# Attention scores as plain fp32 matmuls on 64-row halves of the array, in place of high/low split products

### What is the reference?

```python
q = (x @ Wq).reshape(b, s, H, K)          # H = 8 heads, K = 64
k = (x @ Wk).reshape(b, s, H, K)
v = (x @ Wv).reshape(b, s, H, D)          # D = 128
scores = jnp.einsum('bqhk,bshk->hbqs', q, k) / np.sqrt(K)
scores = jnp.where(scores == 0, -1e9, scores)
att = jax.nn.softmax(scores, axis=-1)
o = jnp.einsum('hbqs,bshd->bqhd', att, v).reshape(b, s, H * D)
o = o @ Wo + bo
```

### What does the change do?

The keys are kept as plain fp32, two heads on the 128 rows (`KF`), and so are the queries (`QF`); the splits and crossings go. A pair of heads is computed together: the even head's matmul takes rows 0 to 63 of the array, the odd head's rows 64 to 127, alternating over the two column halves, into both slots. The scores move behind the transposes and values of every second step. The copies of the four key pairs are shared between ScalarE and VectorE, and the order of slot fills at an image's start changes a little.

```diff
     fills = [("keys", pair) for pair in range(H // 2)]
-    fills += [("values", 0), ("values", 1), ("scores", 0), ("scores", 1), ("values", 2), ("scores", 2), ("values", 3),
-              ("values", 4)]
-    fills += [("scores", g) for g in range(3, STEPS)]
+    fills += [("values", 0), ("values", 1), ("scores", 0), ("scores", 1), ("values", 2), ("values", 3), ("values", 4)]
+    fills += [("scores", g) for g in range(2, STEPS)]
...
-        KHL = sb("KHL", [P, H, SP], F32R)
-        QS = sb("QS", [P, 2, H, P], F32R)
-        QX = sb("QX", [P, 2, H, P], F32R)
+        KF = sb("KF", [P, H // 2, SP])
+        QF = sb("QF", [P, 2, H // 2, P])
...
 (ScalarE)
-                for h in range(H):
-                    n, slot, _ = FILL["keys", h // 2]
-                    half = slice(h % 2 * K, h % 2 * K + K)
+                for pair in range(0, H // 2, 2):
+                    n, slot, _ = FILL["keys", pair]
                     act.wait_ge(filled, at_fill + (n + 1))
-                    nc.scalar.activation(KHL[0:K, h, :], slots[slot][half, AT:AT + SP], ACT.Copy).then_inc(kh_done, 1)
-
-                def queries(t, par):
+                    nc.scalar.activation(KF[:, pair, :], slots[slot][:, AT:AT + SP], ACT.Copy).then_inc(free[slot], 1)
+
+                def queries(t):
                     act.wait_ge(q_psum, at_tile + (t + 2))
-                    nc.scalar.activation(QS[0:K, t % 2, par::2, :],
-                                         Q[K * par:K * par + K, :].rearrange("p (i m) -> p i m", m=P),
-                                         ACT.Copy).then_inc(q_hi, 1)
-                    act.wait_ge(q_hi, (at_tile + t) * 2 + (par + 1))
-                    nc.scalar.activation(QX[K:2 * K, t % 2, par::2, :], QS[0:K, t % 2, par::2, :].bitcast(F32),
-                                         ACT.Copy).then_inc(q_crossed_hi, 1)
+                    nc.scalar.activation(QF[:, t % 2, :, :].rearrange("p i m -> p (i m)"), Q[:, :], ACT.Copy)\
+                        .then_inc(q_evac, 1)
...
                 values(2)
+                values(4)
                 copy_scores(2)
                 exponentials(1)
-                values(4)
...
 (VectorE)
-                for h in range(H):
-                    ...
-                    last = nc.vector.tensor_tensor(KHL[K:2 * K, h, :], slots[slot][half, AT:AT + SP],
-                                                   KHL[0:K, h, :].bitcast(F32), ALU.subtract)
-                ...
-                def queries(t, par):
-                    dve.wait_ge(q_hi, (at_tile + t) * 2 + (par + 1))
-                    nc.vector.tensor_tensor(QS[K:2 * K, t % 2, par::2, :],
-                                            Q[K * par:K * par + K, :].rearrange("p (i m) -> p i m", m=P),
-                                            QS[0:K, t % 2, par::2, :].bitcast(F32), ALU.subtract).then_inc(q_lo, 1)
-                def cross_queries(t, par):
-                    dve.wait_ge(q_lo, (at_tile + t) * 2 + (par + 2))
-                    nc.vector.tensor_copy(QX[0:K, t % 2, par::2, :], QS[K:2 * K, t % 2, par::2, :])\
-                        .then_inc(q_crossed_lo, 1)
-                ...
+                for pair in range(1, H // 2, 2):
+                    n, slot, _ = FILL["keys", pair]
+                    dve.wait_ge(filled, at_fill + (n + 1))
+                    nc.vector.tensor_copy(KF[:, pair, :], slots[slot][:, AT:AT + SP]).then_inc(free[slot], 1)
...
 (TensorE)
                 def scores(g):
                     t, h = divmod(g, H)
-                    to = slot_for("scores", g)
+                    both = [slot_for("scores", g + n) for n in range(2)]
                     if h == 0:
-                        pe.wait_ge(q_crossed_hi, (at_tile + t) * 2 + 2)
-                        pe.wait_ge(q_crossed_lo, (at_tile + t) * 2 + 2)
+                        pe.wait_ge(q_evac, at_tile + (t + 2))
                     for a, c in ((0, FIRST), (FIRST, SP)):
-                        for part, query in enumerate((QS, QX)):
-                            last = nc.tensor.matmul(to[:, AT + a:AT + c], query[:, t % 2, h, :], KHL[:, h, a:c],
-                                                    start=(part == 0), stop=(part == 1))
-                    last.then_inc(filled, 1)
+                        for n, to in enumerate(both):
+                            rows = slice(n * K, n * K + K)
+                            last = nc.tensor.matmul(to[:, AT + a:AT + c], QF[rows, t % 2, h // 2, :],
+                                                    KF[rows, h // 2, a:c], start=True, stop=True)
+                            if c == SP:
+                                last.then_inc(filled, 1)
...
                 for g in range(STEPS):
                     if g % H == QSTEP and g // H + 1 < NT:
                         queries(g // H + 1)
-                    if g + LEAD < STEPS:
-                        scores(g + LEAD)
                     if g >= 1:
                         turn(g - 1)
                     if g >= 2:
                         values(g - 2)
+                    if g % 2 == 1 and g + LEAD < STEPS:
+                        scores(g + LEAD)
```

More of the change, by code:

```diff
@@ L224, in early_fusion_kernel @@
         free = [sem(f"free{s}") for s in range(NSLOTS)]
-        kh_done = sem("kh_done")
         q_psum = sem("q_psum")
-        q_hi = sem("q_hi")
-        q_lo = sem("q_lo")
-        q_crossed_hi, q_crossed_lo = sem("q_crossed_hi"), sem("q_crossed_lo")
+        q_evac = sem("q_evac")
         z_done = sem("z_done")
@@ L385, in _ @@
                 at_slot = [act.snap(b * n) for n in PER_SLOT]
-                for h in range(H):
-                    n, slot, _ = FILL["keys", h // 2]
-                    half = slice(h % 2 * K, h % 2 * K + K)
+                for pair in range(0, H // 2, 2):
+                    n, slot, _ = FILL["keys", pair]
                     act.wait_ge(filled, at_fill + (n + 1))
-                    nc.scalar.activation(KHL[0:K, h, :], slots[slot][half, AT:AT + SP], ACT.Copy).then_inc(kh_done, 1)
-                def queries(t, par):
+                    nc.scalar.activation(KF[:, pair, :], slots[slot][:, AT:AT + SP], ACT.Copy).then_inc(free[slot], 1)
+                def queries(t):
                     act.wait_ge(q_psum, at_tile + (t + 2))
-                    nc.scalar.activation(QS[0:K, t % 2, par::2, :],
-                                         Q[K * par:K * par + K, :].rearrange("p (i m) -> p i m", m=P),
-                                         ACT.Copy).then_inc(q_hi, 1)
-                    act.wait_ge(q_hi, (at_tile + t) * 2 + (par + 1))
-                    nc.scalar.activation(QX[K:2 * K, t % 2, par::2, :], QS[0:K, t % 2, par::2, :].bitcast(F32),
-                                         ACT.Copy).then_inc(q_crossed_hi, 1)
-                queries(0, 0)
-                queries(0, 1)
+                    nc.scalar.activation(QF[:, t % 2, :, :].rearrange("p i m -> p (i m)"), Q[:, :], ACT.Copy)\
+                        .then_inc(q_evac, 1)
+                queries(0)
                 def copy_scores(g):
@@ L447, in _ @@
                         evacuate(g - 1)
-                    if g % H in QSTEPS_ACT and g // H + 1 < NT:
-                        queries(g // H + 1, QSTEPS_ACT.index(g % H))
+                    if g % H == QSTEP and g // H + 1 < NT:
+                        queries(g // H + 1)
                     if g % H == 3:
@@ L454, in _ @@
                         act.wait_ge(pre_evac, 8 + B)
-                        act.wait_ge(q_lo, (at_tile + NT) * 2 + 1)
+                        act.wait_ge(q_evac, at_tile + (NT + 1))
                         nc.scalar.activation(xs[:, :], xT_all[:, bass.ds(b, 1), :].rearrange("p a n -> p (a n)"),
@@ L806, in _ @@
                 at_tile = dve.snap(b * NT)
-                at_head = dve.snap(b * H)
                 at_slot = [dve.snap(b * n) for n in PER_SLOT]
-                for h in range(H):
-                    _, slot, _ = FILL["keys", h // 2]
-                    half = slice(h % 2 * K, h % 2 * K + K)
-                    dve.wait_ge(kh_done, at_head + (h + 1))
-                    last = nc.vector.tensor_tensor(KHL[K:2 * K, h, :], slots[slot][half, AT:AT + SP],
-                                                   KHL[0:K, h, :].bitcast(F32), ALU.subtract)
-                    if h % 2 == 1:
-                        last.then_inc(free[slot], 1)
-                def queries(t, par):
-                    dve.wait_ge(q_hi, (at_tile + t) * 2 + (par + 1))
-                    nc.vector.tensor_tensor(QS[K:2 * K, t % 2, par::2, :],
-                                            Q[K * par:K * par + K, :].rearrange("p (i m) -> p i m", m=P),
-                                            QS[0:K, t % 2, par::2, :].bitcast(F32), ALU.subtract).then_inc(q_lo, 1)
-                def cross_queries(t, par):
-                    dve.wait_ge(q_lo, (at_tile + t) * 2 + (par + 2))
```

(20 more changed lines are left out.)

### What did one profiled run look like?

How to read it: one execution, slowest core, us unless ns; L and a number is a source line. 1 busy time by engine, 2 the same in 40 slices (tenths; PEclk the granted TensorE clock), 3 DMA queues, 4 the chain that set the end, 5 groups by cost and what they waited for, 6 DMA issues and landing times.

```text
span 691.0 us, 14939 instructions
## 1 busy us (share of the span) xinstructions
PE 570.1 (83%) x4067; PEld 513.6 (74%) x4068; DVE 499.1 (72%) x1473; ACT 425.8 (62%) x876; POOL 285.4 (41%) x433
## 2 busy tenths in 40 slices
PE   3994988988878998988798998878898997548894
PEld 2982588988855888988478888864898897447783
DVE  0518788889747898876678898847888897455662
ACT  3113688777547788864587788537877786224551
POOL 3103044565411654565025654540455654523333
PEclk9557999999999999999999999999999999768998
DMA  9639990000000000000000000000000000021000
GB/s 254 142 106 291 274 201 1 2 5 5 2 8 1 5 1 3 7 4 7 2 1 6 4 1 6 5 8 1 2 5 4 5 2 5 8 75 45 20 24 9
DMA packets 35189, 26.96 MB, mean 39 GB/s; under 512 B 2389, under 2 KB 31807, under 8 KB 34972
## 3 DMA queue, kind: packets, MB, share of 16 engines
q1 hardware_dynamic: 30620, 21.58, 12.8%
q0 software_dynamic: 1792, 3.02, 1.4%
q10 hardware_dynamic: 2688, 1.32, 0.9%
HBM read 12.90 MB, written 13.74 MB: 39 GB/s over the span
## 4 chain that ended last, share of the span: by engine, by line
issue 31%; PE 24%; DVE 17%; POOL 14%; ACT 4%; DMA 3%; DVEq 2%; SPq 2%; POOLq 1%; ACTq 0%
POOL pn L603 7%; PE O L1160 7%; PE PT L1150 4%; PE SL L1133 3%; DVE zero_mark L849 3%; DMA h_row<-in_txt_dram 2%; POOL stat L555 2%; PE SL L1179 2%; PE SL L1225 2%; DVE score L856 2%; PE O L1235 2%; PE SL L1169 2%; PE Q L1120 2%; POOL spread L552 1%; DVE QS L822 1%
## 5 line engine op out<-in xcount | busy, mean ns | idle before, releaser
L603 POOL TENSOR_SCALAR pn<-prob,rden 128x577 f32<-128x577 f32 x160 | 129.2, 808 | 261.2 <-DVE rden L840 235.8
L1160 PE MATMUL O<-V,pT 128*128 128x128 f32 (+1 forms) x1600 | 210.4, 279 | 7.4 <-DVE y_row L723 7.4
L1160 PEld LDWEIGHTS O<-V,pT 128*128 128x128 f32 (+1 forms) x1600 | 195.4, 195 | 11.6 <-issue 10.8
L856 DVE CUSTOM_DVE_ANT_0 score<-score,zero_mark 128x577 f32<-128x577 f32 x160 | 134.3, 839 | 12.3 <-DVE zero_mark L849 9.3
L419 ACT ACTIVATE prob<-score,rmax 128x577 f32<-128x577 f32 x160 | 123.9, 774 | 20.3 <-DVE rmax L856 19.2
L1150 PE MATMUL PT<-ident,pn 128*128 128x128 f32 (+1 forms) x800 | 118.7, 280 | 17.6 <-POOL pn L603 17.6
L412 ACT ACTIVATE score<-SL 128x577 f32<-128x577 f32 x160 | 104.5, 653 | 19.1 <-PE SL L1133 5.9
L1150 PEld LDWEIGHTS PT<-ident,pn 128*128 128x128 f32 (+1 forms) x800 | 92.9, 144 | 23.3 <-POOL pn L603 22.8
L1133 PE MATMUL SL<-KHL,QS 128*128 128x290 f32 x320 | 105.3, 343 | 4.4 <-ACT score L412 1.7
L426 ACT ACTIVATE pT<-PT 128x640 f32<-128x640 f32 x80 | 56.2, 703 | 67.4 <-PE PT L1150 65.9
L849 DVE TENSOR_SCALAR zero_mark<-score 128x577 f32<-128x577 f32 x160 | 91.5, 572 | 6.2 <-ACT score L412 4.7
(11 more groups left out here) (169 smaller groups left out, 817.7 us busy)
## 6 DMA issues: line engine op xcount, KB each, us to landing
rows_by_expert<-blank SPq DMA_DIRECT2D x8, 1254.0 KB, 13.9
stage<-in_x_dram SPq DMA_DIRECT2D x12, 196.0 KB
stage<-in_L_ffn_W_dram SPq DMA_DIRECT2D x1, 2048.0 KB, 8.8
stage<-in_L_tok_W_dram SPq DMA_DIRECT2D x1, 1176.0 KB, 5.8
V<-rows_by_expert SPq DMA_DIRECT2D x17, 66.0 KB, 1.8
h_row<-in_txt_dram ACTq DMA_DIRECT2D x4, 256.0 KB, 13.8
V<-in_L_attn_Wv_dram SPq DMA_DIRECT2D x1, 512.0 KB, 7.1
V<-in_L_attn_Wo_dram SPq DMA_DIRECT2D x1, 512.0 KB, 12.8
```

The source lines that it names most:

```text
L603: nc.gpsimd.tensor_scalar(pn[:, g % 2, 0:S], prob[:, g % 2, :], rden[:, g % 2:g % 2 + 1], 1.0, ALU.mult, ALU.mult).then_inc(p_normed, 1)
L856: nc.vector.tensor_tensor_reduce(score[:, g % 2, :], score[:, g % 2, :], zero_mark[:, :], -(K ** -0.5), 3e38, ALU.add, ALU.min, rmax[:, g ...
L1160: last = nc.tensor.matmul(O[:, 0:D], pT[0:n, g % 2, t * P:(t + 1) * P], Vt[0:n, t, h * D:(h + 1) * D], start=(h == 0 and t == 0), stop=(h ...
```

### What were the times without the change?

| what | us |
|---|---|
| median of 3 runs | 690.16 (686.61 to 691.28) |
| span of the profiled execution | 691.0 |
| TensorE matmul busy | 570.1 (83%) |
| TensorE weight load busy | 513.6 (74%) |
| VectorE busy | 499.1 (72%) |
| ScalarE busy | 425.8 (62%) |
| GpSimd busy | 285.4 (41%) |

### What was expected?

The prediction took TensorE to set the pace in the attention loop. Its terms summed as -8 - 12 - 10 + 8 = -22 us, giving 668 us, range 640 to 720 us.

### What happened to the run time?

Change in run time: +1.5%.

The kernel became slower: 701.6 us (700.72 to 703.12) against 690.72 us beside it, a ratio of 1.0152 (95% interval 1.0109 to 1.0196). The profiled execution took 699.0 us.

A forecast was written before the change was run, and what follows sets the result against it.

The forecast's parts named there:

- -8 us for the matmuls: Attention loop's score matmuls on TensorE: halves overlapping, about 0.1 us less per pair, 8 us over 80 pairs.
- -12 us for the lighter VectorE: Splitting work gone from VectorE, 44 us in all; a quarter counted, some 12 us, since TensorE already fills the loop.
- -10 us for the starts of images: Image starts: TensorE's split waits (0.83 and 0.44 us) vanish, as much again in copies; 2.5 us, four times.
- +8 us for the pairs: Scores in pairs behind both slots; every second transpose has only the value product covering its evacuation; 0.1 us per pair.
- 0.97 us at best: Eight score instructions per pair on TensorE, about 0.24 us each, if the two 64-row halves run side by side.
- 1.24 us as the old price of two heads: TensorE's old score time: 0.62 us per head from first score matmul to first transpose behind it.
- The rival named in the prediction: Score halves do not overlap: 0.7 us more per pair, 56 us, less 22 us, about 724 us; slower overall: 0.27.

### Why was the prediction wrong?

Forecast was a faster kernel, 668 us with a range of 640 to 720, from four terms: -8 us for the matmuls, -12 us for the lighter VectorE and -10 us for the starts of images, +8 us for the pairs. Measured: 701.6 us, 1.5% slower (ratio 1.0152). The time lies in the range, but on the other side.

**The main cause**: the score products were moved into pairs on half rows, and the two parts of that cost 30 us, while the work that fell away was worth 18. With the lighter preparation alone (keys and queries copied once and not split; matmuls and order as before) the kernel took 670.3 us. With the order in pairs added (two heads at once into both slots, behind the transposes and values), it took 688.5 us. With the halves added to that, it is the change's 701.6 us.

**The lighter preparation was sized right.** The -22 us (-12 and -10) measured -18. VectorE lost 63 us of work and ScalarE 58, and only 18 came back, as the forecast had argued: VectorE does not set the pace. TensorE does not set it alone either: when the change's half-row matmuls took one pass in place of two, 0.61 us less of TensorE for each of 80 pairs, 49 us, the kernel came down by only some 12 us, to 689.0.

**The pairs were mis-sized**: +8 us forecast, +18 us measured. The forecast charged only the cover of a transpose's evacuation. At the start of each image the first pair waits for both slots, that is for the copies of two value tiles, 1.39 us for the second; the fifth transpose came 3 us later than in the old order, and with the first four heads issued singly, in the old order of fills, these 3 us were gone. The other losses are in the steps. The distance from one head's transpose to the next, by the head's number in its tile of eight heads, from the traces (means over images 2 to 4 from the ninth head on, us; the rows are the kernel before and the three just named):

| kernel | 0 | 1 | 2 | 3 | 4 | 5 | 6 | 7 | sum |
|---|---|---|---|---|---|---|---|---|---|
| before | 2.78 | 2.76 | 2.23 | 2.10 | 3.47 | 2.16 | 2.76 | 3.57 | 21.82 |
| preparation, old order | 2.40 | 2.23 | 2.32 | 2.14 | 3.24 | 2.16 | 2.75 | 3.58 | 20.82 |
| preparation, pairs, old matmuls | 3.06 | 2.08 | 2.76 | 1.72 | 3.32 | 1.89 | 3.20 | 3.29 | 21.31 |
| the change | 3.36 | 2.08 | 2.96 | 1.77 | 3.14 | 1.86 | 3.39 | 3.21 | 21.78 |

All scores of a pair fall into the even distances. The odd ones get shorter, but by less than half a microsecond: 1.72 us is about what a transpose (0.55 us) and a value product (1.1 us) take, and the distance at head 7 stays above 3.2 us in all four. In the old order one head's scores, some 0.54 us, lay in that long distance; without them it is only 0.29 us shorter, so about half of them was hidden there, and in pairs they land at head 6 and lengthen it by 0.45 us. That the waits at heads 4 and 7 belong to the routing work of GpSimd and VectorE is argued from the order of the kernel; no run took that work away.

Part of the 18 us is not shown to belong to the pairs at all. The pairs' run also has a longer turn from one image to the next, 7.5 us in place of 5.8, with TensorE idle for 3.1 to 4.3 us ahead of the first key matmul and not 2.4 to 2.9; the three turns make 3.7 us. Behind it TensorE had the lower of its two clock levels, 1.2 GHz, for 6.8 us and not for 3.4. Around the start of the third image, first the run with the old order, then that with the pairs, then the change (stretch us, its length, TensorE's busy us, granted clock, DMA):

```profile
323.60:327.00 3.40, 3.40 (x8) 0.50 0.02 5
```

```profile
329.00:335.80 6.80, 5.75 (x12) 0.50 0.01 2
```

```profile
334.80:341.60 6.80, 5.33 (x11) 0.50 0.01 2
```

What the low clock costs is seen within one kernel: in that with half rows at one pass, in the same order, it lasted 6.8 us at the second image and 3.4 us at the third, and the first score came 12.9 and 11.3 us behind the first key matmul. In the pairs' run it came 12.7 us behind it, in the old order 9.7. So of the 3 us at an image's start the order explains about 2 and the clock about 1 (an estimate from these four times).

**The matmuls had the wrong sign**: -8 us forecast, +12 measured. The step that failed is not the overlap but a term that the forecast put at nothing, the price of going into half rows and out again. The forecast took eight instructions side by side for 0.97 us at best, 1.2 us if only neighbouring ones overlap; the trace shows the two halves starting together, 6 to 7 ns apart in nearly every couple, and 0.84 us from the first to the last of eight starts. With the same plain fp32 on all 128 rows, at the same array time and in the same order (half of the scores left out), the scores added 0.98 us per pair to TensorE's stream; on half rows they add 1.26. The difference, 0.29 us from the unrounded medians, lies in the way in (0.203 us in place of 0.110), in the first instructions (0.35 us in place of 0.25 to the next start) and in the way out (0.33 us, where an instruction takes 0.24). The old matmuls in pairs add 1.07 us. So the array time fell by the 0.1 us that the forecast had counted, and entry and exit turned it into 0.2 us more, 16 us over 80 pairs, of which 12 to 13 were measured. The forecast's 1.24 us as the old price of two heads was too high by the 0.09 us per head which the value matmul ahead of it already pays.

The run on all 128 rows took 688.0 us, a ratio of 0.9927 against 1.0152, as it should if entry and exit are the cost. It is not the whole of the 13.6 us: in the profiled executions 4.7 us of the 11.7 us between the two lie in the three turns, which are short in this run, and it issues six instructions for a pair and not eight. The comparison with the old matmuls in pairs is nearly free of the first of these, as both have the long turns: there 10.7 of 12.9 us lie within the images.

This bears on two statements of the Trainium skill, "TensorEngine Tiling (Array Packing)". Under Key Properties it says that tiles work independently and in parallel; the trace agrees, with starts 6 to 7 ns apart. It also says there that changing the tiling mode drains TensorE; the trace agrees in that entry and exit cost more than the instructions, together about 0.29 us per pair more than with full rows, but it does not show that the drain is the mechanism: the records show the delay only.

**The rival named in the prediction**, that the halves would not overlap at all and the time would be 724 us, is refuted by the starts 6 to 7 ns apart. (Its sum also leaves out the 8 us that the forecast itself charged for the pairs.) The kernel became slower in another way.

**Not settled**: the turn from one image to the next takes 7.5 us in the change and 6.1 before. The trace names only TensorE's own issue as what the first key matmul waited for, 12.6 us in three turns in place of 8.5. It is neither the pairs nor the half rows as such: the two other runs with the pairs' order, half rows at one pass and plain fp32 on full rows, have turns of 6.1 and 5.8 us. Why it is longer in some kernels was not tried. Nor was it tried to make pairs without placing them behind the transposes and values; the 18 us hold for both together.

### What carries over to other kernels?

A change that frees a busy engine off the path brings little, here 18 of 63 us, and even that is lost when the engine on the path pays for it. Count what a special mode of the array costs to enter and to leave, per use: side by side at full overlap, the eight instructions were worth 0.1 us less per pair than the eight they replaced, and the way in and out cost 0.29 us on top. When work is bundled, look at where the waits of the other engines lie: scores that were spread over all steps hid in part in waits which the bundles miss, and a bundle that needs two buffers starts with the later one. And before a difference is put down to an edit, look where in the trace it lies: here some microseconds sat in a turn of the loop and in the clock behind it.

### What did the runs show of the hardware?

- Two 64-row fp32 matmuls on different halves of the rows start 6 to 7 ns apart and, but for the first couple, together take no longer than one: 0.35 us from the first couple of instructions to the second and 0.24 us between the later ones, where full-row instructions of 290 columns start 0.24 to 0.25 us apart.
- Going from full rows into half rows and back cost about 0.29 us per pair of heads more than plain fp32 on full rows: 1.26 us in place of 0.98 added to TensorE's stream.
- In one kernel the lower clock level lasted 6.8 us behind one turn of the loop and 3.4 us behind the next, and the first score came 12.9 and 11.3 us behind the first key matmul.
- Halving the array time of the scores (one pass in place of two) did not make the kernel faster than the full-row matmuls in the same order, 689.0 against 688.5 us: the saved time turned into waits for the normalised probabilities, and in a stretch behind waits the granted clock fell to 0.52.
- The first image took 133 to 136 us from its first key matmul to its last transpose in every kernel, also in the one that needs 121 us for each of the others. In the fastest kernel GpSimd sat 4.8 us at the first scatter of rows there; the kernel has it wait for the blanks that are written to memory. What was gained came from images 2 to 4.
